# Path factors moved from VectorE's adds to ScalarE at the end of a graph kernel

## The diff under test

Once a chunk of SUM is whole, ScalarE multiplies its 16 paths' columns in place by their factors, one activation of 128x320 for each path over all ten tiles of nodes. VectorE's adds become a plain tensor_tensor and wait for a count of these activations, `scaled`, instead of for the stores of the chunks. For this ScalarE's last pair of groups is taken out of its loop. ScalarE issues the store of the last tile from its own queue; SyncE issued it before.

```diff
+    scaled = sem("scaled")
...
         store(LATE, 1, out_late, 1)
-        sp.wait_ge(out_late, 2)
-        sp.dma_start(dram["out"][(NT - 1) * P:N, :], out_tiles(NT - 1, 1)[0:LAST, 0, :]).then_inc(out_stored, 16)
         sp.wait_ge(out_stored, 16 * 4)
...
             if n > 0:
                 dve.wait_ge(summed[i], n)
+            dve.wait_ge(scaled, n + 1)
             seg = ROW[:, rows, bass.ds(segs[n], EXT)]
-            nc.vector.scalar_tensor_tensor(seg, SUM[:, rows, n * EXT:(n + 1) * EXT], keep["coef"][:, n:n + 1], seg, ALU.mult, ALU.add).then_inc(summed[i], 1)
+            nc.vector.tensor_tensor(seg, SUM[:, rows, n * EXT:(n + 1) * EXT], seg, ALU.add).then_inc(summed[i], 1)
...
                 dve.wait_ge(res_loaded, 16)
-                dve.wait_ge(stored, (NG - 1) * NC + 1)
...
             add(1, n)
-            if (n + LEAD) % PC == 0:
-
-                dve.wait_ge(stored, (NG - 1) * NC + (n + LEAD) // PC + 1)
             add(0, n + LEAD)
...
+        def factors(c):
+
+
+            for n in range(c * PC, (c + 1) * PC):
+                columns_of = SUM[:, :, n * EXT:(n + 1) * EXT]
+                nc.scalar.activation(columns_of, columns_of, ACT.Identity, scale=keep["coef"][:, n:n + 1]).then_inc(scaled, 1)
+
         def group(g, half, turn):
...
-                    with act.If(turn > 0):
+                    if isinstance(turn, int):
                         store(g * NC - 1, NC - 1, 1)
                         seed(NC - 1, 0)
-                        act.sem_inc(waited_a, 1)
+                    else:
+                        with act.If(turn > 0):
+                            store(g * NC - 1, NC - 1, 1)
+                            seed(NC - 1, 0)
+                            act.sem_inc(waited_a, 1)
...
-                else:
-                    with act.If(turn < NG // 2 - 1):
-                        if c == 0:
...
-                        else:
-                            seed(c - 1, 0)
-                        act.sem_inc(waited_a, 1)
+                elif not isinstance(turn, int):
+                    if c == 0:
...
+                    else:
+                        seed(c - 1, 0)
+                    act.sem_inc(waited_a, 1)
+                elif c > 0:
+                    factors(c - 1)
                 extra_windows(g, c, half)
 
-        groups(act, group)
+        with act.Fori(0, NG // 2 - 1) as turn:
+            for half in range(2):
+                group(turn * 2 + half, half, turn)
+        for half in range(2):
+            group(NG - 2 + half, half, NG // 2 - 1)
         store(NG * NC - 1, NC - 1, 1)
+        factors(NC - 1)
...
+        act.wait_ge(out_late, 2)
+        nc.scalar.dma_start(dram["out"][(NT - 1) * P:N, :], out_tiles(NT - 1, 1)[0:LAST, 0, :]).then_inc(out_stored, 16)
```

More of the change, by code:

```diff
@@ L1383, in group @@
                         seed(c - 1, 1)
-                else:
-                    with act.If(turn < NG // 2 - 1):
-                        if c == 0:
[L1387 to L1390, removed]
-                        else:
-                            seed(c - 1, 0)
-                        act.sem_inc(waited_a, 1)
-                extra_windows(g, c, half)
-        groups(act, group)
+                elif not isinstance(turn, int):
+                    if c == 0:
+                        act.reg_add(ahead_g, turn * 2, 2)
+                        following = act.snap(ahead_g, True, min_val=2, max_val=NG - 2)
+                        windows_of(act, span[0], following)
+                        group_onehots(following, 0)
+                    else:
[3 more added lines that the diff above has]
+                    factors(c - 1)
+                extra_windows(g, c, half)
+        with act.Fori(0, NG // 2 - 1) as turn:
[3 more added lines that the diff above has]
+            group(NG - 2 + half, half, NG // 2 - 1)
         store(NG * NC - 1, NC - 1, 1)
+        factors(NC - 1)
         for i, tiles in enumerate((HALVES[0], range(LATE, NT))):
```

## The program it belongs to

```python
x1 = x_nodes[src].reshape(-1, N_SEG, EXTENT)        # 20000 edges, 16 segments of 32
x2 = x_edges.reshape(-1, N_SEG, EXTENT)
i1, i2, i3 = (path_indices[:, 0], path_indices[:, 1], path_indices[:, 2])   # 64 paths
contrib = path_coeffs[None, :, None] * x1[:, i1, :] * x2[:, i2, :]
edge_out = jnp.zeros((x2.shape[0], N_SEG, EXTENT)).at[:, i3, :].add(contrib)
out = jnp.zeros((n_nodes, OP_SIZE)).at[dst].add(edge_out.reshape(-1, OP_SIZE))
...
x = _layernorm(x + _L0_gnn_ref(...), axis=-1)
x = _layernorm(x + _L1_gnn_ref(x, edge_attr_512, ...), axis=-1)             # 1250 x 512
```

## Where the time went without the edit

| | before |
|---|---|
| median of 3 runs | 1533.33 us (1532.11 to 1533.35) |
| profiled execution, own time | 1532.78 us |
| its span in the trace | 1530.7 us |
| TensorE matmul busy | 1430.9 us, 93% |
| VectorE busy | 931.0 us, 61% |
| ScalarE busy | 508.8 us, 33% |

### One profiled run, no edit

The page is one execution under the profiler, slowest core; times in us unless marked ns, Lnnn a source line. Parts: engine busy times, 40 slices in busy tenths (PEclk is TensorE's granted clock), DMA queues, the critical chain, the costliest instruction groups (busy, mean ns, idle before and its releaser), DMA issues.

```text
span 1530.7 us, 26641 instructions
## 1 busy us (share of the span) xinstructions
PE 1430.9 (93%) x5972; PEld 787.1 (51%) x5983; DVE 931.0 (61%) x2457; ACT 508.8 (33%) x1039; POOL 407.1 (27%) x331
## 2 busy tenths in 40 slices
PE   7999999999999899999999399999999999999970
PEld 6998784444444566665666134444444444444430
DVE  7998633211100455665766677787786767667787
ACT  3011220000000555555555413234343534544411
POOL 0000005000000234332232464454455335434200
PEclk8999999999999999999999789999999999999995
DMA  4000242222021444333443255455354444443501
GB/s 144 0 0 0 110 158 103 98 64 103 35 89 42 159 122 133 110 121 112 146 136 117 81 148 158 130 153 156 120 155 144 132 117 148 149 125 113 172 1 67
DMA packets 96798, 167.28 MB, mean 109 GB/s; under 512 B 36398, under 2 KB 36649, under 8 KB 96685
## 3 DMA queue, kind: packets, MB, share of 16 engines
q1 hardware_dynamic: 50989, 90.27, 17.5%
q0 software_dynamic: 45696, 75.84, 17.4%
HBM read 139.83 MB, written 26.07 MB: 108 GB/s over the span
## 4 chain that ended last, share of the span: by engine, by line
PE 87%; DVE 3%; DMA 3%; issue 3%; POOL 1%; ACT 1%; DVEq 1%; ACTq 0%; SPq 0%; POOLq 0%
PE ps L1436 38%; PE ps L896 18%; PE ps L946 9%; PE ps L815 7%; PE ps L931 6%; PE ps L836 3%; PE ps L907 2%; DMA AROW<-counts,LIST 2%; DVE ROW L1202 1%; PE ps L797 1%; PE ps L978 1%; PE ps L856 1%; PE ps L816 1%; PE ps L921 1%; POOL X L1110 1%
## 5 line engine op out<-in xcount | busy, mean ns | idle before, releaser
L1436 PE MATMUL ps<-PR,S 125*128 125x512 f32 x1352 | 601.0, 604 | 27.8 <-ACTq L1297 23.1
L1436 PEld LDWEIGHTS ps<-PR,S 125*128 125x128 f32 x1352 | 249.8, 192 | 339.7 <-issue 339.7
L1106 POOL DMA_INDIRECT X<-x_mid,IDX x152 | 258.4, 1700 | 57.9 <-issue 40.5
L1135 DVE TENSOR_TENSOR PR<-X,X 125x256 f32 (+1 forms) x656 | 219.2, 410 | 84.9 <-PE ps L1437 78.3
L1135 DVE TENSOR_TENSOR PR<-X,shared_kept 125x256 f32 x640 | 218.7, 416 | 79.3 <-PE ps L1437 79.3
L687 DVE TENSOR_TENSOR RL<-H,RH 128x512 fp32r<-128x512 f32 x240 | 156.6, 684 | 103.2 <-ACT RH L400 86.5
L946 PE MATMUL ps<-W,shared_kept 128*128 x384 | 178.3, 597 | 1.1 <-ACT shared_kept L419 1.1
L675 DVE TENSOR_TENSOR AG<-ps,BB 128x512 f32<-128x512 f32 x40 | 27.6, 691 | 229.0 <-PE ps L896 229.0
L896 PE MATMUL ps<-W,shared_kept 128*128 128x512 f32 x320 | 142.4, 598 | 0.0
L896 PE MATMUL ps<-W,XT 128*128 128x512 f32 x320 | 140.6, 592 | 0.0
L931 PE MATMUL ps<-RH,ATS 128*128 128x512 f32 x240 | 116.2, 484 | 3.5 <-DVE RL L687 3.4
(11 more groups left out here) (215 smaller groups left out, 1243.5 us busy)
## 6 DMA issues: line engine op xcount, KB each, us to landing
shared_kept<-in_edge_attr SPq DMA_DIRECT2D x10, 2000.0 KB
X<-in_edge_attr SPq DMA_DIRECT2D x9, 2000.0 KB
hidden<-H SPq DMA_DIRECT2D x40, 256.0 KB, 2.0
W<-in_Wl SPq DMA_DIRECT2D x8, 1024.0 KB, 6.0
W<-in_Wr SPq DMA_DIRECT2D x8, 1024.0 KB, 8.6
BB<-in_bl SPq DMA_DIRECT2D x28, 256.0 KB, 4.3
counts<-X SPq DMA_DIRECT2D x10, 640.0 KB, 3.0
ROW<-x_mid SPq DMA_DIRECT2D x1, 2560.0 KB, 9.7
```

The source lines that it names most:

```text
L1106: nc.gpsimd.indirect_dma_start(out=X1[half][0:EP, j, :], out_offset=None, in_=dram["x_mid"], in_offset=bass.IndirectOffsetOnAxis(ap=IDX[0: ...
L1135: ins = nc.vector.tensor_tensor(PR[c % 2][0:EP, tiles, j * EXT:(j + 1) * EXT], X1[half][0:EP, tiles, bass.ds(off[j], EXT)], X2[half][0:EP, ...
L1436: nc.tensor.matmul(bank, onehot, PR[c % 2][0:EP, j, :], start=False, stop=True, skip_group_check=True)
```

## Timing with the edit

The edit hardly moved the run time (-0.27%).

The changed kernel took 1528.88 us (median of 20 runs, 1525.83 to 1534.12), the kernel before 1533.61 us in the same measurement (20 runs). The ratio is 0.9973, 95% interval 0.9963 to 0.9982: 4.1 us faster, by 2.8 to 5.7 us. The two medians lie 4.7 us apart, which is inside that interval; the text goes by the ratio.

What follows compares the result with a forecast made beforehand. VectorE was taken to bound the time where the change acts: 114 shorter adds save 7.7 us, 2.5 us is taken back, leaving 5.2 us. Forecast 1528.2 us, range 1525.5 to 1531.2, with 0.70 for faster by over 0.2%.

Steps and rivals of the forecast that it cites:

- What bounds the stretch: After VectorE's last products at 1476.1 us, 114 adds bound the time; each microsecond taken from them comes off the end.
- The saving of one add: VectorE's add as plain tensor_tensor: 311 ns estimated against 379 ns, 0.068 us less, 7.7 us over 114 adds.
- What is given back: On VectorE's adds, a second semaphore wait and register loads that hide less well take back 2.5 us.
- just ahead: ScalarE's factors, about 0.55 us each, end near 1500.5 us, before VectorE's last whole sums near 1506.
- The strongest rival: ScalarE's factors cost 0.73 us or more, end at 1512; VectorE waits, time 1533 us; chance of no change (within 0.2%) 0.25.
- The last store: At the kernel's end, bytes bound the transfers from 1522.6 to 1529 us, so ScalarE issuing the last store gains nothing.

## Afterwards

### Why the prediction was right, and where its terms were off

The main cause of the gain is the shorter add. The prediction put the time at 1528.2 us, a gain of 5.2 us; measured were 1528.88 us and a gain of 4.1 us (2.8 to 5.7). It gave a chance of 0.70 to a gain of over 0.2%; the ratio says 0.27%, and its interval reaches down to 0.18%. With only the three-operand add put back into the changed kernel, the whole gain was gone (ratio to the kernel before 1.0002, interval 0.9992 to 1.0011). Traced from the start of the 114 adds to the end, that kernel needed 55.9 us, the changed one 50.6 us and the kernel before 54.6 us: the add's form gains 5.3 us, and the rest of the change costs 1.3 us there.

**What bounds the stretch: right.** The prediction said that 114 adds on VectorE stand on the path to the end, so that each microsecond off them comes off the time. The adds became 3.75 us shorter in the traces (36.10 to 32.35 us) and the stretch to the end 4.0 us.

**The saving of one add: 0.068 us forecast, 0.061 us measured.** The prediction scaled the *duration* of a tensor_tensor to 160 elements, 311 ns, against 379 ns. The duration came out at 317 ns, 0.062 us less. Adds overlap, and what counts is the distance from one start to the next: 0.297 us before, 0.236 us after, so 7.0 us in 114 adds and not 7.7. Here both ways give the same saving, so the miss lies in the 311 ns. They were scaled from 277 ns, which is the shortest product of 125x128 and not a typical one. The kernel before has these means (the number behind the busy time, in ns):

```profile
L1135 DVE TENSOR_TENSOR PR<-X,X 125x256 f32 x624 | 212.6, 416 | 80.2 <-PE ps L1437 78.3 <-issue 2.0
L1135 DVE TENSOR_TENSOR PR<-X,X 125x128 f32 x32 | 6.7, 283 | 4.6 <-DMA X<-x_mid,src_kept 4.6
```

Scaled from 283 and 416 ns, 160 elements come to 316 ns. The Trainium skill, "VectorE: DVE Perf Modes", section "The TRN2 errata — SBUF-src ops pay a fixed extra latency per instruction", gives an fp32 tensor_tensor add (N + 151) cycles at 0.96 GHz, an estimate of 324 ns for 160 elements; the trace agrees to 2% with 317 ns.

**What is given back: 2.5 us forecast, about 3.3 us measured.** The prediction took 2.5 us back for the second semaphore wait and for register loads that hide less well. After every eighth add VectorE's sequencer loads registers for 0.346 us. Before, 0.14 us of each of 13 loads showed between the adds; now 0.34 us shows, which makes 13 x 0.20 = 2.6 us. Three pauses at no load, which the prediction had no term for, make the rest: each puts a start 0.23 + (0.317 - 0.236) = 0.31 us late, and before there was one such pause that put it 0.20 + (0.379 - 0.297) = 0.28 us late, so 0.7 us more. With 7.0 - 2.6 - 0.7 = 3.7 us the sum meets the 3.75 us by which the 114 adds became shorter; another 0.2 us came off behind them. The forecast of 5.2 us was thus too high by both of its terms.

With the loads and most address computations left out, the pauses vanished and the 114 adds took 27.03 us, 0.237 us each. With one wait for the factors a chunk in place of one an add they took 30.99 us instead of 32.35: the waits account for 1.4 us of what is given back, and they act by the pauses (4.1 us in 16 of them with the waits, 2.7 us in 14 without), since the distance of the adds inside a packet of eight stays at 0.236 us. So a load showed as 0.14 us in the kernel before, as 0.22 us with the extra waits and the old add, as 0.28 us with the shorter add and without the extra waits, and as 0.34 us with both.

**ScalarE: the side was right, the size too cautious.** The prediction allowed 0.55 us a factor, ending "just ahead" of VectorE. One factor lasts 0.546 us, but factors overlap: sixteen took 7.34 us, 0.453 us from start to start. The prediction's 0.55 us lay between the duration of a 128-element activation, 386 ns, and 0.73 us, which is a fifth of five overlapping 512-element ones (3.63 us); one of those lasts 0.80 us. The Trainium skill, "VectorE: DVE Perf Modes", section "The TRN2 errata — SBUF-src ops pay a fixed extra latency per instruction", gives ScalarE 224 cycles and one for each element at 1.2 GHz, an estimate of 0.453 us for 320 elements; the trace agrees with 0.453 from start to start. The four chunks and the copies between them took 32.6 us, from 1467.9 to 1500.5, where 38.5 us were forecast. That they ended at the very 1500.5 us of the prediction is chance, as they began 5.9 us later in this trace than it had them begin. VectorE added until 1513.8.

The trace still names ScalarE's factors as what ended 1.8 us of VectorE's pauses:

```profile
DVE ROW L1204 <- issue: 2.3, 9, 0.3
DVE ROW L1204 <- ACT SUM L1367: 1.8, 7, 0.3
```

These are VectorE's waits in the changed kernel from 1482 to 1513 us (total us, times, longest us). Pauses of the same 0.26 us stand under both names. The one before the add at 1497.50 us has ScalarE's name, and that add, of the 28th path, needs a factor of the second chunk, which was multiplied from 1476.31 to 1483.65, 14 us earlier. All pauses vanished when the register loads and address computations went and the factors stayed. The profile puts an add that waits on two counts down to the count that changed last. The strongest rival, a factor of 0.73 us or more that holds VectorE to 1512 and the time to 1533 us, had its condition missed by 0.28 us a factor.

**The last store: right.** It was forecast to gain nothing since the bytes bound that stretch. With only this part of the change in the kernel before, the ratio was 0.9998 (0.9983 to 1.0013), and 8.9 us passed from the first store to the end, against 8.8. The Trainium skill, "Trainium Kernel Development and Optimization", section "Key Constraints", says that DMAs of several engines' queues share the same 16 DMA engines and that issuing from several saves only the sequencer's issue time. The trace agrees: the issue moved earlier relative to the first store (3.97 us behind it before, 2.61 us after), and the end did not.

### What to carry to other kernels

When a row of short instructions is priced, take the distance between starts and not an instruction's duration: for ScalarE's factors it was 0.453 against 0.546 us, while for the adds both gave the same saving. Take a typical row to scale from, not the shortest. Then ask what the longer instruction was hiding: here register loads on the same queue gave back 2.6 us of 7.0. A wait that is added to every instruction can cost although the awaited work is long done, here 1.4 us in 114 adds; one wait for a whole batch was cheaper, as the producer was well ahead. Moving a factor to an idle engine paid because it turned a 0.297 us operation into a 0.236 us one on the engine that set the end, while the 64 activations ran unseen.

### What the runs showed of the hardware

At one shape, 128x160 in fp32, VectorE started a scalar_tensor_tensor with a per-partition factor every 0.297 us and a tensor_tensor every 0.236 us, although both read the same two tensors. The 0.236 us stood without the address computation of most adds (55 ns each on the sequencer) and, in another run, without the extra semaphore instruction (21 ns), so it looks like the engine's own pace; a run without both was not made. A load of four registers takes 0.346 us on VectorE's queue; it showed as 0.14 us beside adds 0.297 us apart and as 0.28 us beside adds 0.236 us apart, and with one more semaphore wait of 21 ns on every add as 0.22 and 0.34 us.
